# Normalization sums on ScalarE, one Silu for the gate of x, and separate tiles and banks for the last group's expert pairs

### Which function is being tuned?

```python
def ln(x): m = mean(x); v = var(x); return (x - m) / sqrt(v + 1e-5)

h  = x + mamba(ln(x)*g1 + b1)        # mamba: in_proj, conv of 4 taps + silu, x_proj, softplus(dt),
                                     #   h_t = exp(dt*A)*h_{t-1} + dt*x*B ; y = C.h + D*x,
                                     #   y * silu(z), out_proj; 512 channels, 16 states
a  = h + gelu((ln(h)*g2 + b2) @ w1 + c1) @ w2 + c2
x2 = ln(x + a)
p  = softmax(x2 @ gate); top 2 of 8 experts per token
y  = sum_e p_e * (silu(x2 @ wg_e) * (x2 @ wu_e)) @ wd_e  + shared expert of the same shape
out = ln(x2 + y)
```

### What does the change do?

Three of the four normalizations (of x, of h and of the output) get their statistics from ScalarE: a Copy that also accumulates the row's sum, GpSimd's -sum/D, then a Square with that as bias that accumulates the squared deviations. The gate of x becomes one Silu over all four channel tiles after the taps, without Tanh and without VectorE's product (so w_x is no longer halved). Exp and Ln of dt cover four channel tiles at once instead of two. The last group's eight pairs get a strand `last` of their own: weights and tokens go to tiles that the last batch no longer needs, all weights are loaded before the tokens, and the pairs take six PSUM banks in turn, as a pipeline of three steps. The table of places is a new one.

```diff
+        wx_last = [wx[P0 % 2], wx[(P0 + 1) % 2]] + [pair_of(v[:]) for v in (dt[0], dt[1], dtx[0], dtx[1], xc[o], acc[z])]
+        xin_last = [xin[P0 % 2], xin[(P0 + 1) % 2]] + [rows_of(v[:]) for v in (*dBx, xnT[o], xt[NB % NX_IN], xt[(NB + 1) % NX_IN])]
+        xsT_last, ge_last = hs[0:NLAST], [Bbc[q // 2][:, 0, q % 2 * HALF:(q % 2 + 1) * HALF] for q in range(NLAST)]
+        ps_last = [psE, psP, *psA, *psH]
...
# SyncE
+            def last():
+                g, b = NG - 1, NB - 1
+                for q in range(NLAST):
+                    yield b
+                    if q == 0:
+                        pad(g)
+                        sp.wait_ge(s_scan, NB * STEPS)
+                        sp.wait_ge(s_y_turned, NB * CT)
+                    if q < 2:
+                        sp.wait_ge(s_down_e, P0 - 1 + q)
...
+                        sp.dma_start(wx_last[q][:, i, :], a["experts"].rearrange("e p f -> (e p) f")[
+                            bass.ds(e, P), :]).then_inc(s_wx_last[q], 16)
+                for q in range(NLAST):
+                    yield b
+                    if q == 0:
+                        all_rows(g)
...
+                        sp.dma_start(xin_last[q][:, i, :], X_slots[g % 2][bass.ds(r, P), :]).then_inc(s_xin_last[q], 16)
+                for q in range(NLAST):
...
+                        sp.dma_start(Y_slots[g % 2][bass.ds(r, P), :], xin_last[q][:, i, 0:D]).then_inc(s_Y_last, 16)
...
# GpSimd
+            def normed(k, n, s_var, s_rstd, s_norm, b):
+                pool.wait_ge(s_total[k], (n + 1) * NTB)
+                pool.tensor_scalar(less[k][:], total[k][:], -1.0 / D, None, ALU.mult).then_inc(s_less[k], 1)
+                yield b
+                pool.wait_ge(s_squares[k], (n + 1) * NTB)
...
+                pool.tensor_scalar(ve[k][:], squares[k][:], 1.0 / D, EPS, ALU.mult, ALU.add).then_inc(s_var, 1)
...
# ScalarE
+            def square(k, n, src, b, s_var, spare):
+                for t in range(NTB):
...
+                    act.activation(spare(t), src(t), ACT.Square, bias=less[k][:, t:t + 1],
+                                   accum_out=squares[k][:, t:t + 1]).then_inc(s_squares[k], 1)
...
+                        act.activation(tok_pre[b % 2][:, t, :], x[:, t, :], ACT.Copy,
+                                       accum_out=total["pre"][:, t:t + 1]).then_inc(s_total["pre"], 1)
+                    yield from square("pre", b, lambda t: x[:, t, :], b, s_var_pre, lambda t: tok_pre[b % 2][:, t, :])
...
-                        yield b
-                        act.wait_ge(s_tap, per_batch(b, j, CT) * (NK - 1))
-                        act.activation(bank(b, j)[:], c[:, j, :], ACT.Tanh, scale=0.5).then_inc(s_tanh_x, 1)
+                    yield b
+                    act.wait_ge(s_tap, (b + 1) * CT * (NK - 1))
+                    act.activation(c[:], c[:], ACT.Silu).then_inc(s_silu_x, 1)
...
+                    act.activation(dtx[s2][:], dtx[s2][:], ACT.Exp, scale=-1.0).then_inc(s_dt_exp, 1)
+                    act.wait_ge(s_dt_exp, b + 1)
+                    act.activation(dtx[s2][:], dtx[s2][:], ACT.Ln, bias=1.0).then_inc(s_dt_ln, 1)
...
-                        act.activation(h1[:, 2 * q:2 * q + 2, :], psG[q][:].rearrange("p (t d) -> p t d", d=D),
-                                       ACT.Copy).then_inc(s_h1, 1)
+                        act.activation(h1[:, t, :], psG[t // 2][:, t % 2 * D:(t % 2 + 1) * D], ACT.Copy,
+                                       accum_out=total["mid"][:, t:t + 1]).then_inc(s_total["mid"], 1)
+                    act.wait_ge(s_gated, (b + 1) * CT)
+                    yield from square("mid", b, lambda t: h1[:, t, :], b, s_var_mid, lambda t: tok_post[:, t, :])
...
+                            act.activation(fx[:, t, :], fx[:, t, :], ACT.Copy, accum_out=total["fin"][:, t:t + 1]).then_inc(
+                                s_total["fin"], 1)
+                        yield from square("fin", f, lambda t: fx[:, t, :], b, s_var_fin, lambda t: squared[:])
...
# TensorE
                         if b and j:
-                            pe.wait_ge(s_silu_x, per_batch(b, j - 1, CT))
+                            pe.wait_ge(s_tap, per_batch(b, j - 1, CT) * (NK - 1))
...
+            def last():
+                for s_ in range(NLAST + 2):
+                    for q, step in ((s_ - 2, 2), (s_ - 1, 1), (s_, 0)):
+                        bank_, w = ps_last[q % NPS], wx_last[q]
...
...
# VectorE
-                        dve.bn_stats(stats["pre"][:, t, :], x[:, t, :]).then_inc(s_bn_pre, 1)
...
-                        dve.bn_aggr(mv["pre"][:, t, :], stats["pre"][:, t, :]).then_inc(s_mean_pre, 1)
...
-                        dve.wait_ge(s_tanh_x, per_batch(b, j, CT))
-                        dve.scalar_tensor_tensor(out=c[:, j, :], in0=bank(b, j)[:], scalar=1.0, in1=c[:, j, :],
-                                                 op0=ALU.add, op1=ALU.mult).then_inc(s_silu_x, 1)
...
-                    yield from norm(b, b * 2, lambda t: h1[:, t, :], s_h1)
...
-                            dve.bn_stats(stats["fin"][:, t, :], fx[:, t, :]).then_inc(s_bn_fin, 1)
```

More of the change, by code:

```diff
@@ L157, in build @@
     for b in range(first[0] + groups[0] - 1, PERIODS):
-        g = sum(first[g] + groups[g] - 1 <= b for g in range(NG))
+        g = min(sum(first[g] + groups[g] - 1 <= b for g in range(NG)), NG - 1)
         waiting = pairs_to[g - 1] - ended
-        left = groups[g] - (b - first[g] + 1) if g < NG else 1
+        left = max(groups[g] - (b - first[g] + 1), 1)
         take = min(waiting, PAIRS_MAX, -(-waiting // left))
-        ready = sum(groups[g] for g in range(NG) if pairs_to[g] <= ended)
+        ready = sum(groups[g] for g in range(NG - 1) if pairs_to[g] <= ended) + (groups[NG - 1] if b >= NB else 0)
         done = min(ready - finished, 1 if b < NB - 9 else 2 if b < NB - 5 else 3)
@@ L169, in build @@
         ended, finished = ended + take, finished + done
+    P0, NLAST = pairs_to[NG - 2], tiles[NG - 1] // 2
     group_of_pair = [g for g in range(NG) for _ in range(tiles[g] // 2)]
@@ L214, in build @@
         post_tmp = sb("post_tmp", [P, CT, T])
-        stats = {k: sb(f"stats_{k}", [P, NTB, 6]) for k in ("pre", "post", "fin")}
-        mv = {k: sb(f"mv_{k}", [P, NTB, 2]) for k in ("pre", "post", "fin")}
-        ve = {k: sb(f"ve_{k}", [P, NTB]) for k in ("pre", "post", "fin")}
+        stats, mv = sb("stats", [P, NTB, 6]), sb("mv", [P, NTB, 2])
+        total = {k: sb(f"total_{k}", [P, NTB]) for k in ("pre", "mid", "fin")}
+        squares = {k: sb(f"squares_{k}", [P, NTB]) for k in ("pre", "mid", "fin")}
+        less = {k: sb(f"less_{k}", [P, NTB]) for k in ("pre", "mid", "fin")}
+        squared = sb("squared", [P, D])
+        ve = {k: sb(f"ve_{k}", [P, NTB]) for k in ("pre", "mid", "post", "fin")}
         m_half = sb("m_half", [P, NTB])
-        rs = {k: sb(f"rs_{k}", [P, NTB]) for k in ("pre", "post", "fin")}
-        nb = {k: sb(f"nb_{k}", [P, NTB]) for k in ("pre", "post", "fin")}
+        rs = {k: sb(f"rs_{k}", [P, NTB]) for k in ("pre", "mid", "post", "fin")}
+        nb = {k: sb(f"nb_{k}", [P, NTB]) for k in ("pre", "mid", "post", "fin")}
         mx, sm, top2, key1, key2 = [sb(f"r1_{i}", [P, NTB]) for i in range(5)]
@@ L270, in build @@
         s_xin, s_wx, s_Y_out = [[sem(f"{n}{i}") for i in range(2)] for n in ("xin", "wx", "Y_out")]
+        s_wx_last, s_xin_last = [[sem(f"{n}_last{q}") for q in range(NLAST)] for n in ("wx", "xin")]
+        s_Y_last = sem("Y_last")
         s_B_in = [sem(f"B_in{i}") for i in range(NBB)]
         s_zeroed, s_consts, s_halved, s_A_exp = sem("zeroed"), sem("consts"), sem("halved"), sem("A_exp")
-        s_bn_pre, s_mean_pre = sem("bn_pre"), sem("mean_pre")
         s_bn_post, s_mean_post = sem("bn_post"), sem("mean_post")
-        s_tap, s_silu_x, s_scan, s_weighed = sem("tap"), sem("silu_x"), sem("scan"), sem("weighed")
+        s_tap, s_scan, s_weighed = sem("tap"), sem("scan"), sem("weighed")
         s_silu_z, s_gated, s_diag = sem("silu_z"), sem("gated"), sem("diag")
-        s_bn_fin, s_mean_fin, s_norm_fin, s_rstd_fin = [sem(n + "_fin") for n in ("bn", "mean", "norm", "rstd")]
+        s_norm_fin, s_rstd_fin = [sem(n + "_fin") for n in ("norm", "rstd")]
+        s_norm_mid, s_rstd_mid, s_var_mid = [sem(n + "_mid") for n in ("norm", "rstd", "var")]
+        s_total = {k: sem(f"total_{k}") for k in ("pre", "mid", "fin")}
+        s_less = {k: sem(f"less_{k}") for k in ("pre", "mid", "fin")}
+        s_squares = {k: sem(f"squares_{k}") for k in ("pre", "mid", "fin")}
         s_route, s_silu_s, s_hidden_s = sem("route"), sem("silu_s"), sem("hidden_s")
@@ L386, in B_spread, with pad @@
                         s_B_in[g % NBB], 16)
+            def pad(g):
+                sp.wait_ge(s_meta, (g + 1) * NMETA)
+                if g < 2:
+                    sp.wait_ge(s_Y_cleared[g], CLEARS * 16)
+                    sp.wait_ge(s_zeros, 16)
+                    sp.wait_ge(s_behind, 32)
+                for e in range(NE):
```

(160 more changed lines are left out.)

281 lines of the change are left out of this document (117 added, 164 removed), and 29 rows, old and new, of the table AT.

### What does the profiler show before the change?

The page is one execution under the profiler, slowest core; times in us unless marked ns, Lnnn a source line. Parts: engine busy times, 40 slices in busy tenths (PEclk is TensorE's granted clock), DMA queues, the critical chain, the costliest instruction groups (busy, mean ns, idle before and its releaser), DMA issues. The chain is left out here.

```text
span 5644.0 us, 75862 instructions
## 1 busy us (share of the span) xinstructions
PE 4329.5 (77%) x20928; PEld 2991.4 (53%) x20928; DVE 4657.8 (83%) x7212; ACT 3195.6 (57%) x5088; POOL 3587.7 (64%) x2252
## 2 busy tenths in 40 slices
PE   4777777788778777777787887777788888887763
PEld 2454445555555555555555555555555555655542
DVE  6888888888888898888888888988988898888820
ACT  4555555555555556556665665665666565565521
POOL 4566666556555567666666766666677775777732
PEclk7888888898889999999999999999999999998885
DMA  1422222233333323332232333223244442555553
GB/s 62 107 78 79 77 72 75 75 105 104 113 113 95 114 85 98 95 101 87 80 91 77 102 93 101 86 76 97 77 120 122 121 116 81 146 151 138 156 136 94
DMA packets 357156, 563.53 MB, mean 100 GB/s; under 512 B 40433, under 2 KB 203378, under 8 KB 356610
## 3 DMA queue, kind: packets, MB, share of 16 engines
q1 hardware_dynamic: 253250, 398.07, 23.4%
q0 software_dynamic: 49152, 67.27, 5.8%
q10 hardware_dynamic: 54336, 93.34, 5.0%
HBM read 440.66 MB, written 186.05 MB: 111 GB/s over the span
## 5 line engine op out<-in xcount | busy, mean ns | idle before, releaser
L504 POOL TENSOR_TENSOR dBx<-dtx,Bbc 128x1024 f32<-128x1024 f32 x1024 | 2441.6, 2415 | 1011.4 <-DVE hs L1076 911.7
L1076 DVE TENSOR_TENSOR_SCAN hs<-ps,dBx 128x512 f32<-128x512 f32 x2048 | 2403.5, 1207 | 192.6 <-ACT ps L655 133.4
L655 ACT ACTIVATE ps<-dt,A 128x512 f32<-128x512 f32 x2048 | 1393.0, 690 | 829.8 <-DVE hs L1076 712.1
L840 PE MATMUL ps<-ident,hs 128*128 128x128 f32 x8192 | 1335.8, 303 | 418.3 <-DVE acc L1092 224.9
L840 PEld LDWEIGHTS ps<-ident,hs 128*128 128x128 f32 x8192 | 1030.3, 155 | 833.0 <-DVE acc L1092 456.5
L1092 DVE SCALAR_TENSOR_TENSOR acc<-ps,C_tok,acc 128x512 f32<-128x512 f32 x1792 | 1288.4, 739 | 191.1 <-PE ps L840 168.8
L805 PE MATMUL ps<-xnT,w_in 128*128 128x512 f32 x512 | 360.0, 842 | 273.4 <-DVE xc L1066 170.3
L557 POOL DMA_INDIRECT fx<-Y_slots,slots x256 | 405.2, 1583 | 210.1 <-DMA fx<-shared 131.4
L536 POOL DMA_INDIRECT X_slots<-xs,slots x256 | 256.6, 1002 | 385.3 <-DVE slots L1210 317.4
L1061 DVE SCALAR_TENSOR_TENSOR xc<-ps,conv_w,xc 128x511 f32<-128x511 f32 (+2 forms) x384 | 286.3, 746 | 178.0 <-ACT xc L615 170.9
L997 PE MATMUL ps<-xsT,wx 128*128 128x128 f32 x2560 | 353.2, 294 | 61.3 <-ACT xsT L739 61.3
(11 more groups left out here) (166 smaller groups left out, 6113.3 us busy)
## 6 DMA issues: line engine op xcount, KB each, us to landing
Bbc<-B_scratch SPq DMA_DIRECT2D x512, 256.0 KB
wx<-in_experts SPq DMA_DIRECT2D x320, 384.0 KB
Y_slots<-zeros ACTq DMA_DIRECT2D x228, 256.0 KB
xin<-X_slots SPq DMA_DIRECT2D x320, 128.5 KB
Y_slots<-xin SPq DMA_DIRECT2D x320, 128.0 KB
xt<-in_x SPq DMA_DIRECT2D x32, 512.0 KB, 5.4
shared<-xt ACTq DMA_DIRECT2D x32, 512.0 KB
fx<-shared SPq DMA_DIRECT2D x32, 512.0 KB, 3.6
```

What stands on the lines that cost most here:

```text
L504: pool.tensor_tensor(dBx[u % 3][:], dtx[b % 2][:, 2 * h:2 * h + 2, :], Bbc[g % NBB][:, n % CH:n % CH + 1, :].broadcast_to([P, 2, T]), ALU. ...
L655: act.activation(psA[s % 2][:], dt[b % 2][:, j, :], ACT.Exp, scale=A[:, j, n:n + 1]).then_inc(s_dA, 1)
L840: i = pe.transpose(psH[w % 2][:, j * P:(j + 1) * P], hs[(n * CT + j) % NHB][:, t * P:(t + 1) * P], ident[:])
L1076: dve.tensor_tensor_scan(hs[s % NHB][:], psA[s % 2][:], dBx[s // 2 % 3][:, s % 2, :], 0.0, ALU.mult, ALU.add).then_inc(s_scan, 1)
```

### What were the times without the change?

| | |
|---|---|
| median of 3 runs | 5640.32 us (5627.19 to 5643.27) |
| profiled execution, its time and its span | 5645.75 us, 5644.0 us |
| busy: VectorE, TensorE, GpSimd, ScalarE | 4657.8 (83%), 4329.5 (77%), 3587.7 (64%), 3195.6 us (57%) |
| the scans, VectorE | 2403.5 us, x2048 |
| their exponentials, ScalarE | 1393.0 us, x2048 |
| bn_stats of x, of h, of x2, of the output | 44.6, 47.8, 49.9, 46.3 us |
| bn_aggr of x, of h and x2 together, of the output | 11.6, 23.9, 11.9 us |
| mean granted TensorE clock | 0.896 |

### Faster or slower?

Run time went down by 3.4%.

| | before | changed |
|---|---|---|
| median | 5639.85 us (5627.19 to 5643.27, 4 runs) | 5451.53 us (5427.44 to 5453.3, 4 runs) |
| ratio, 95% interval | | 0.966 (0.9629 to 0.9691) |
| span of the profiled execution | 5644.0 us | 5451.4 us |
| busy: VectorE | 4657.8 us | 4418.7 us (81%) |
| busy: ScalarE | 3195.6 us | 3392.8 us (62%) |

A forecast was written before the change was run, and what follows sets the result against it. The prediction took VectorE to bound the long middle. From 5640 us it took 160 us for the middle (258 us of work less about 100 us given back) and 45 us for the tail: 5435 us, range 5350 to 5520.

The forecast's parts named there:

- What bounds the middle: Middle, 2000 to 3500 us: VectorE bounds it, busy 1314 of 1500 us, with ScalarE busy only 897.
- The work taken away, 258 us: VectorE's work in the middle: three statistics with aggregation, 171 us, plus x's gate's last step, 87 us; 8 us per batch.
- ScalarE's new work, near 400 us: ScalarE: six passes of 128 instructions at about 0.58 us, less h1's old copy; near 400 us more, fitting its idle time.
- 100 us given back, through the exponentials: Scans: long ScalarE blocks delay exponentials, costing 2 to 4 us per batch, about 100 us, leaving 160 us gained.
- Table loads: ScalarE: 1.28 us each; Silu blocks exponentials some 4.6 us, Exp and Ln with two loads some 6.6 us.
- The tail, 45 us: Last group's eight pairs: six banks and early weights give about 60 us instead of 113; net gain 45 us.
- the weights loaded during the last batch: Tail: with this and six banks, PE's 7 us per pair should set the pace.
- the final normalization: Tail: sum, square and scale in series on ScalarE give back 5 us.
- The way to slower: ScalarE's in-order queue starves the scan by 10 us a batch, 320 us in all: about 5660 us; chance of slower 0.03.

### Why the prediction came out right

The time forecast was 5435 us, from 5350 to 5520; it is 5451.5 us. That it came within 17 us is in part luck: the stretch of the scans gave 140.5 us where 160 us were forecast, the tail 55 us where 45 us were, and the terms below missed in both directions. The main cause of the 188 us is the work taken off VectorE while the scans run: with the three statistics put back on VectorE the kernel took 81 us more, and the new gate alone in the kernel before made it 62 us faster (an interval of 34 to 80 us; part of it may come from the shorter chain through the bank of x's gate and not from the work). The separate strand of the last group's pairs is the third part: with it undone the time rose by 40 us, and the stretch behind the last scan by 53.6 us. The three ratios, 1.44, 1.02 and 0.71 points, make 3.17 of the 3.40 points measured; the rest is within their intervals. Exp and Ln over four channel tiles were not tried alone, nor were the new places with the new work.

- **What bounds the middle.** The forecast said VectorE, busy 1314 of 1500 us. It held: while the scans run VectorE's work fell by 222 us and the stretch by 140.5 us (170.7 us in the profile with the pairs' strand alone undone, so one profile is sure to 30 us), although ScalarE's busy time rose by 167 us.
- **The work taken away, 258 us.** The groups summed gave 258 us, the profile's busy time fell by 239.1 us (4657.8 to 4418.7 us). The gate gave its 87 to 91 us; the statistics gave 150 us and not 171 us, since short operations in a row overlap in time and the sum of the groups counts that twice.
- **ScalarE's new work, near 400 us.** The six passes of sums and squares were priced at 0.58 us each, from a pass with scale and bias. Squares took 0.50 us, sums 0.37 to 0.41 us, 342 us in all, and each brought a read of the accumulator of 0.19 us that was not in the sum. The reads add up to 147 us but overlap the passes beside them: where nothing stands between, sums start 0.40 us apart and squares 0.49 us. With the passes and their reads left out and h copied as before, ScalarE's busy time was 304 us less, so this term was about 100 us too high. By the Trainium skill, page "ScalarE: Activation LUTs", section "What ACT_TABLE_LOAD costs", a pass over N columns takes about 280 ns + 0.833 N ns with a bias from memory and 186 ns + 0.833 N ns with none; for 256 columns that makes, as an estimate, 493 and 399 ns. The trace agrees with 498 to 505 ns for the squares, and within 7% with 374 to 411 ns for the sums.
- **100 us given back, through the exponentials.** The size was near: VectorE's idle time while the scans run rose by 81 us, or by 54 us in the profile of the changed kernel with the pairs' strand alone undone. The step that failed is its place. The scan's wait for its exponential rose by 23 us only, from 110.2 to 132.9 us. (The 133 us that the forecast names for it before hold 23.2 us ahead of the first scan.) Most of the idle time showed up at the experts' hidden product (87 to 279 us), some at the weighted sum (168 to 218 us, 191 us in that other profile), while the wait of the first tap fell from 158 to 49 us. ScalarE's sums and squares account for the rise at the exponential: without them that wait fell by 25 us, and the kernel was 41 us faster, of which the intervals leave 13 to 70 us. The wait at the experts' product stayed at 270 us without them and at 232 us with the statistics back on VectorE, and was 88 us with the new gate in the old places, so it goes mainly with the new places of the queues; which of them causes it was not tried. About 20 us of it lie at the 25 products whose Tanh had a table load just ahead, behind the block of Exp and Ln; most of the rest came behind TensorE's up products.
- **Table loads.** Each took the 1.28 us forecast. Their number fell from 255 to 193, though each of the 32 Silus has one before it: Ln now runs once a batch and no longer twice (32 loads before it and not 64), and those before an exponential of the scan fell from 125 to 69. With the new gate alone in the old places there were 319. Exp, Ln and two loads took 6.4 us at a stretch (from 3040.7 to 3047.1 us) where 6.6 us were forecast; the forecast's own terms add up to 6.8 us.
- **The tail, 45 us.** It gave 55 us, by another sum. (The forecast's own terms, 113 less 60 less 5 us, make 48 and not 45 us.) The forecast had the weights loaded during the last batch. They were not: which expert a tile belongs to is known only after the last batch is routed, and the 16 weight loads stand between the padding and the tokens' loads in SyncE's queue, from 5346.0 to 5363.3 us. From the padding to the first turned tile it took 35.6 us, and with the old way of pairs 24.3 us. So the new strand begins 11 us late. In return TensorE went through a pair in 4.3 us and not in 7 us, for its granted clock was 0.90 over the pairs (5370 to 5413 us) against 0.52 before (5500 to 5609 us): the sixteen up products took 1.95 us, which is the higher of the clock's two levels (2.4 GHz), instead of 3.77 us at the lower one (1.2 GHz). At 5372 us, after 40 us without a matmul, they still took 3.75 us. The pairs took 42.5 us and not 60 us. Of the 108.1 us before, 32 us were TensorE's three waits for the next tokens between the pairs, which are gone; what the banks and what the clock gave of the rest was not tried apart. From the last product to the end of the span it was 38.5 us instead of 35.2 us, 3.3 us more where 5 us were forecast for the final normalization.
- **The way to slower.** Starving of the scan by 10 us a batch did not come; ScalarE's passes cost 41 us over the span, about 1.3 us a batch.

### What carries over to other kernels?

When the engine that sets the pace is idle one eighth of the time because of others, do not count each microsecond taken from it as a whole one. Here the statistics gave 0.54 us per microsecond when they moved to ScalarE, and 0.8 when they were left out on both engines (122 us for 150 us). The gate gave 0.7 (0.4 to 0.9 by the interval), and it also shortened a chain. Operations of in-order queues that are woven by hand fit one set of work only: to try a part of such a change alone, add it to the kernel before by leaving operations out, and don't put old operations back between new places: the kernel with the old gate put back that way took 850 us more. Before counting on an early load, look for when its address is known, and where in its queue it would stand.

### What did the runs show of the hardware?

A sum that ScalarE accumulates brings a second instruction, a read of 0.19 to 0.20 us for 128 x 1. It begins before the pass ends, and the next pass begins before the read ends. In the changed kernel:

```profile
3052.77 0.42 ACT L693 ACTIVATE dtx<-xt 128x256 f32<-128x256 f32 x1
3053.08 0.20 ACT L693 ACTIVATION_READ_ACCUMULATOR dtx<-xt 128x1 f32 x1
3053.17 0.41 ACT L693 ACTIVATE dtx<-xt 128x256 f32<-128x256 f32 x1
```

Such passes start 0.40 us apart, 0.01 us less than one takes. Passes of 0.59 us without a read, back to back, start 0.49 us apart, 0.10 us less than one takes. So a read costs some 0.09 us of ScalarE's time and not 0.19 us.

A table load costs ScalarE 1.28 us and nothing around it. ScalarE in order of time in the changed kernel:

```profile
3040.72 1.90 ACT L739 ACTIVATE dtx<-dtx 128x2048 f32<-128x2048 f32 x1
3042.64 1.28 ACT L741 ACT_TABLE_LOAD   x1
3043.93 1.91 ACT L741 ACTIVATE dtx<-dtx 128x2048 f32<-128x2048 f32 x1
```

Exp ends at 3042.62 us, the load begins 0.02 us later, and Ln begins 0.01 us after it. The Trainium skill, page "ScalarE: Activation LUTs", section "What ACT_TABLE_LOAD costs", has 1283 ns for the load, which the trace agrees with, and 1380 ns more for a drain at every switch, which it does not show.

The granted clock of TensorE behind the scans was 0.66 before (583 matmul records in 279.1 us) and 0.78 in the changed kernel (587 in 224.0 us). Over the eight pairs alone it was 0.52 where their 192 matmuls took 109 us, with pauses of 10 to 11 us, and 0.90 where they took 43 us, in which only the first steps and the very last product ran at the lower level.
